# Layer one's edge stage of a two-layer graph network: pieces of two rows and one 256-column product per slot

## The edit

A piece has two rows instead of five, and a tile nine gathers instead of four: 18 slots per tile instead of 20. The scaled features and the attention products of a slot lie side by side in one buffer (`SW`, a ring of four), so that a slot has one product of 256 columns in place of two of 128. The scaled features are no longer written over the gathered ones; the ring of gathered pieces has eight buffers of two rows in place of six of five. Steps of `own` and `node`, four per tile, come at pieces 0, 2, 4 and 6 of a tile's nine (`unit`).

```diff
-PIECE = 5
-NQ = 4
+PIECE = 2
+NQ = 9
...
+def unit(g):
+
+    return 4 * (g // NQ) + g % NQ // 2 if g % NQ in (0, 2, 4, 6) else -8
...
+E_LOOP = E_END * NQ // 4 + 1
...
-        GB = [take(PIECE, RW) for _ in range(6)]
+        MK = h16(take(NPIECE // 2))
+        GB = [take(PIECE, RW) for _ in range(8)]
...
-        UW += [take(PIECE, 128) for _ in range(2)]
+        SW = [take(PIECE, 256) for _ in range(4)]
         OHW = [take(PIECE, 128) for _ in range(3)]
...
             def gath0(g):
                 t, i = g // NQ, g % NQ
                 waitn(e, "e_ti", t + 1)
-                waitn(e, "e_d", g - 5)
-                e.indirect_dma_start(out=GB[g % 6].rearrange("p a b -> p (a b)"), out_offset=None, in_=runs_m,
-                                     in_offset=bass.IndirectOffsetOnAxis(ap=TI[:, t, i:i + 1], axis=1)).then_inc(S(f"e_g{g % 6}"), 16)
+                waitn(e, "e_u", g - 7)
+                e.indirect_dma_start(out=GB[g % 8].rearrange("p a b -> p (a b)"), out_offset=None, in_=runs_m,
+                                     in_offset=bass.IndirectOffsetOnAxis(ap=TI[:, t, i:i + 1], axis=1)).then_inc(S(f"e_g{g % 8}"), 16)
...
             def weigh(g):
-                waitn(e, f"e_g{g % 6}", 16 * (g // 6 + 1))
+                waitn(e, f"e_g{g % 8}", 16 * (g // 8 + 1))
+                waitn(e, "e_d", g - 3)
                 for s in range(PIECE):
-                    v = GB[g % 6][:, s, :]
-                    a = e.activation(v[:, 0:128], v[:, 0:128], ACT.Copy, scale=v[:, FW + 1:FW + 2])
+                    v = GB[g % 8][:, s, :]
+                    a = e.activation(SW[g % 4][:, s, 0:128], v[:, 0:128], ACT.Copy, scale=v[:, FW + 1:FW + 2])
...
-            for g in range(E_END):
+            for g in range(E_LOOP):
                 if g < NGA:
                     edge0(g)
-                for j, o in owned(g):
+                for j, o in owned(unit(g)):
                     own(j, o)
-                for p, o in dense(g, AT_B):
+                for p, o in dense(unit(g), AT_B):
                     node(p, o)
...
                 for s in range(PIECE):
                     first, end = (i == s == 0), (i == NQ - 1 and s == PIECE - 1)
-                    e.matmul(AC(p)[:, h, 0:128], OHW[g % 3][:, s, :], GB[g % 6][:, s, 0:128], start=first, stop=False)
-                    m = e.matmul(AC(p)[:, h, 128:256], OHW[g % 3][:, s, :], UW[g % 3][:, s, :], start=False, stop=end)
+                    m = e.matmul(AC(p)[:, h, :], OHW[g % 3][:, s, :], SW[g % 4][:, s, :], start=first, stop=end)
...
             def ready(g):
-                v, t, b5 = GB[g % 6], g // NQ, [128, PIECE, 128]
-                waitn(e, f"e_g{g % 6}", 16 * (g // 6 + 1))
+                v, t, b5 = GB[g % 8], g // NQ, [128, PIECE, 128]
+                waitn(e, f"e_g{g % 8}", 16 * (g // 8 + 1))
                 waitn(e, "e_d", g - 2)
                 waitn(e, "e_it", t + 1)
                 e.tensor_tensor(OHW[g % 3], IT[t % 3].unsqueeze(1).to_broadcast(b5), v[:, :, FW].unsqueeze(2).to_broadcast(b5),
                                 ALU.is_equal).then_inc(S("e_oh"), 1)
                 waitn(e, "e_sw", g + 1)
-                e.tensor_tensor(UW[g % 3].rearrange("p s (h d) -> p s h d", h=4), v[:, :, 0:128].rearrange("p s (h d) -> p s h d", h=4),
+                e.tensor_tensor(SW[g % 4][:, :, 128:256].rearrange("p s (h d) -> p s h d", h=4),
+                                SW[g % 4][:, :, 0:128].rearrange("p s (h d) -> p s h d", h=4),
                                 v[:, :, 128:FW].unsqueeze(3).to_broadcast([128, PIECE, 4, 32]), ALU.mult).then_inc(S("e_u"), 1)
```

More of the change, by code:

```diff
@@ L90 @@
 SHARED.update({"g_" + n: ("b_" + m, 2 * NP) for n, m in (("n1", "nm"), ("b1", "bn"), ("a1", "ag"))})
-SHARED.update({f"f_g{g + 4}": (f"e_g{g}", 16 * ((NGA - g + 5) // 6)) for g in range(4)})
+SHARED.update({f"f_g{g + 4}": (f"e_g{g}", 16 * ((NGA - g + 7) // 8)) for g in range(4)})
 SHARED.update({"e_" + n: ("s_" + m, NB) for n, m in (("d", "val"), ("u", "u"), ("oh", "q"), ("it", "c"), ("mk", "oc"), ("ix", "od"), ("ti", "df"))})
@@ L233, in gnn @@
         tabs = sb("tabs", [128, 3 * NGT * 4])
-        scr = sb("scr", [128, 5008])
+        scr = sb("scr", [128, 5104])
         has = sb("has", [128, NT])
@@ L358, in gnn @@
         t5, q5 = take(1), take(NQ)
-        MK = h16(take(NPIECE // 2))
         def twos(v):
@@ L394, in gnn @@
         X0 = [take(2, 256) for _ in range(2)]
-        GB = [take(PIECE, RW) for _ in range(6)]
+        MK = h16(take(NPIECE // 2))
+        GB = [take(PIECE, RW) for _ in range(8)]
         US = take(2, 128)
         SQ0 = take(2, 128)
-        UW = [take(PIECE, 128)]
-        take(8192 - 7732)
+        take(8192 - 5792)
         X1 = [take(2, 256) for _ in range(2)]
@@ L677, in _ @@
             e.memset(tpad[:, :, 0:COLS - 1], -2.0).then_inc(S("s_tp"), 1)
-            for k in range(4):
+            for k in range(NQ):
                 e.wait_ge(s_const, 16)
@@ L1166, in index @@
                 for i in range(NQ):
-                    v = PS[6][:, 8 * (t % 2) + 2 * i:8 * (t % 2) + 2 * i + 1]
+                    v = PS[6][:, 64 + 32 * (t % 2) + 2 * i:64 + 32 * (t % 2) + 2 * i + 1]
                     k = MK[0:NB, 128 * i:128 * (i + 1)]
@@ L1573, in index @@
                 waitn(e, "e_ix", t + 1)
-                e.tensor_tensor(TI[:, t, :], PS[6][:, 8 * (t % 2):8 * (t % 2) + 8].rearrange("p (a b) -> p a b", b=2)[:, :, 0], q5, ALU.add)\
+                e.tensor_tensor(TI[:, t, :], PS[6][:, 64 + 32 * (t % 2):64 + 32 * (t % 2) + 2 * NQ].rearrange("p (a b) -> p a b", b=2)[:, :, 0], q5, ALU.add)\
                  .then_inc(S("e_ti"), 1)
-            e.wait_ge(S("s_i5"), 4)
+            e.wait_ge(S("s_i5"), NQ)
             e.wait_ge(S("s_ex"), 6 * NB)
@@ L1672, in node @@
                 if o == 0:
-                    waitn(e, "e_d", 8 * (p + 1))
+                    waitn(e, "e_d", 2 * NQ * (p + 1))
                     waitn(e, "d_as", p + 1)
```

## What the kernel has to compute

```python
edge_index = jnp.stack([src, dst])
x = _layernorm(x + gnn0(x, src, dst, edge_weight, W, b, att, scale, offset))
x = _layernorm(x + gnn1(x, edge_index, W_msg, b_msg, W_upd, b_upd, gamma, beta))

def gnn0(feat_in, row, col, adj_vals, W, b, att, scale, offset):     # 4 heads of 32
    feat = relu(einsum('nd,ohdk->ohnk', feat_in, W) + b[:, :, None, :])
    feat_self, feat_nei = feat[0], feat[1]
    att_s = leaky(einsum('hnk,hk->hn', feat_self, a_self))
    att_n = leaky(einsum('hnk,hk->hn', feat_nei, a_neigh))
    edge_w = (att_s[:, row] + att_n[:, col]) * adj_vals
    msgs = edge_w[..., None] * feat_nei[:, col, :]
    agg = segment_sum(msgs, row, num_segments=N)
    # then feat_self and agg are normalised per head, scaled, joined to 256 columns
```

## Where the time went without the edit

| | before |
|---|---|
| median of 3 runs | 4436.8 us (4433.5 to 4443.49) |
| profiled execution | 4438.74 us, span 4436.0 us |
| mean granted TensorE clock, share of full speed | 0.977 |
| PE (TensorE) busy | 3958.8 us, 89% |
| DVE (VectorE) busy | 3435.7 us, 77% |
| ACT (ScalarE) busy | 2796.6 us, 63% |
| POOL (GpSimd) busy | 2660.9 us, 60% |
| HBM read / written | 548.22 / 193.43 MB |

### Its profile

The page is one execution under the profiler, slowest core; times in us unless marked ns, Lnnn a source line. Parts: engine busy times, 40 slices in busy tenths (PEclk is TensorE's granted clock), DMA queues, the critical chain, the costliest instruction groups (busy, mean ns, idle before and its releaser), DMA issues.

```text
span 4436.0 us, 91507 instructions
## 1 busy us (share of the span) xinstructions
PE 3958.8 (89%) x29127; PEld 3399.4 (77%) x29127; DVE 3435.7 (77%) x7626; ACT 2796.6 (63%) x7220; POOL 2660.9 (60%) x2816
## 2 busy tenths in 40 slices
PE   3999999989999999999988888888888888888886
PEld 2999999989998999998976666666666666666665
DVE  7787888868888888888865777777777777777776
ACT  3666777766666666666645666666666666666664
POOL 2665677743333333333317777777777777777774
PEclk9999999999999999999998999999999999999998
DMA  4555444445555555555545566556666655656555
GB/s 120 171 178 186 161 160 160 160 180 173 168 170 172 170 171 170 169 167 170 169 123 169 174 173 177 176 171 180 173 173 176 177 171 176 178 174 176 177 173 117
DMA packets 374991, 746.15 MB, mean 168 GB/s; under 512 B 59379, under 2 KB 214845, under 8 KB 374489
## 3 DMA queue, kind: packets, MB, share of 16 engines
q0 software_dynamic: 113952, 357.63, 29.2%
q1 hardware_dynamic: 260569, 382.64, 26.2%
HBM read 548.22 MB, written 193.43 MB: 167 GB/s over the span
## 4 chain that ended last, share of the span: by engine, by line
PE 53%; POOL 30%; issue 10%; DMA 3%; DVE 3%; ACT 1%; DVEq 0%; SPq 0%; ACTq 0%; POOLq 0%
POOL arena L749 30%; PE ps L1225 10%; PE ps L1226 10%; PE ps L1076 10%; PE ps L1207 6%; PE ps L1066 2%; PE ps L1082 2%; PE ps L1136 2%; PE ps L1106 2%; DMA arena<-d_p,tabs 2%; PE ps L1147 2%; PE ps L1248 1%; PE ps L1259 1%; PE ps L1061 1%; PE ps L1277 1%
## 5 line engine op out<-in xcount | busy, mean ns | idle before, releaser
L749 POOL DMA_INDIRECT arena<-d_p,tabs x1628 | 1562.7, 960 | 545.5 <-issue 490.2
L1248 PE MATMUL ps<-arena 128*128 128x256 f32 x3256 | 889.8, 404 | 187.3 <-DVE big L1761 182.7
L735 POOL DMA_INDIRECT arena<-d_m,scr x392 | 486.8, 1242 | 836.4 <-PE ps L1226 660.5
L1259 PE MATMUL ps<-big,scr 128*128 x3256 | 814.4, 388 | 168.5 <-DVE arena L1771 157.2
L1248 PEld LDWEIGHTS ps<-arena 128*128 128x128 f32 x3256 | 600.0, 196 | 427.8 <-DVE big L1761 219.1
L1034 ACT ACTIVATE arena<-arena 128x1024 f32<-128x1024 f32 x407 | 430.2, 1057 | 724.6 <-DVE arena L1771 723.9
L1259 PEld LDWEIGHTS ps<-big,scr 128*128 128x128 f32 x3256 | 614.2, 193 | 305.4 <-issue 222.3
L1761 DVE SCALAR_TENSOR_TENSOR big<-big,tabs,ps 128x256 f32 x1628 | 773.6, 475 | 90.8 <-DVE big L1761 83.4
L1771 DVE TENSOR_TENSOR arena<-arena,ps 128x512 f32<-128x512 f32 x814 | 522.5, 682 | 379.8 <-DMA arena<-d_p,tabs 365.0
L1225 PE MATMUL ps<-arena,scr 128*128 128x128 f32 x3920 | 777.5, 280 | 2.1 <-DVE arena L1617 2.1
L921 ACT ACTIVATE arena<-arena 128x128 f32<-128x128 f32 x1960 | 605.9, 390 | 20.9 <-DMA arena<-d_m,scr 20.9
(11 more groups left out here) (280 smaller groups left out, 6110.7 us busy)
## 6 DMA issues: line engine op xcount, KB each, us to landing
arena<-d_loc SPq DMA_DIRECT2D x407, 256.0 KB, 3.8
d_m<-arena SPq DMA_DIRECT2D x108, 603.0 KB, 2.9
d_m<-arena SPq DMA_DIRECT2D x108, 469.0 KB, 2.9
arena<-d_p,tabs POOLq DMA_INDIRECT x1628, 3.4
arena<-in_xT_dram SPq DMA_DIRECT2D x96, 256.0 KB, 3.8
d_xp<-arena SPq DMA_DIRECT2D x49, 256.0 KB, 2.1
arena<-d_xp SPq DMA_DIRECT2D x49, 256.0 KB, 3.4
d_x<-arena SPq DMA_DIRECT2D x49, 256.0 KB, 2.2
```

Of the source, the lines that this page charges most:

```text
L735: e.indirect_dma_start(out=GB[g % 6].rearrange("p a b -> p (a b)"), out_offset=None, in_=runs_m, in_offset=bass.IndirectOffsetOnAxis(ap=TI ...
L749: e.indirect_dma_start(out=G1[j % 8][:, k, :], out_offset=None, in_=d_p, in_offset=bass.IndirectOffsetOnAxis(ap=tabS[:, j, k:k + 1], axis= ...
L1248: m = e.matmul(turn(H, AB)[:, k * 256:k * 256 + 256], OH1[(j - 2) % 4][:, 2 * h + k, :], G1[(j - 2) % 8][:, 2 * h + k, :], start=True, sto ...
L1259: m = e.matmul(turn(H, QB)[:, k * 256:k * 256 + 256], OT1[j % 2][:, 2 * h + k, :], big[:, ts[2 * h + k] + 1, :], start=True, stop=True)
```

## Timing with the edit

The kernel now needs 1.4% more time.

| | before | changed |
|---|---|---|
| median | 4435.15 us (6 runs, 4429.65 to 4443.49) | 4495.97 us (6 runs, 4491.23 to 4501.02) |
| ratio | | 1.0136, 95% interval 1.0123 to 1.0149 |
| profiled span | 4436.0 us | 4495.5 us |
| TensorE busy | 3958.8 us | 3903.8 us |
| GpSimd busy | 2660.9 us | 3061.2 us |

The kernel became 61 us slower, and the loss lies in this stage: from its first gather to its last it takes 1380.8 us, where it took 1311.8, 69 us more. Some 8 us come back behind the stage, which I did not follow up.

A forecast was written before the change was run, and what follows sets the result against it. TensorE was taken to bound the stage; its 12.75 us a tile plus a little stalling made 13.25, 0.35 less than before, times 98 tiles 34 us less: 4403 us, range 4345 to 4485, chance 0.56 for faster.

The forecast's parts named there:

- TensorE's work per tile: Layer-one stage, TensorE: products 1.1 us less, ten further index products about 0.25 us more; about 12.75 us a tile, from 13.6.
- VectorE: Layer-one stage, VectorE: eighteen 256-element operations at 0.35 us for eight at 0.74, wider mask 0.7 more; about 11.7 a tile.
- GpSimd: Layer-one stage, GpSimd: nine gathers instead of four, estimated at 1.4 us each, 12.6 us a tile.
- The rival: Layer-one stage: gathers stay at 1.56 us issue to issue, GpSimd sets 14.0 us a tile, 4476 us; slower had chance 0.34.
- the long gathers: GpSimd: long gathers started while VectorE's equality operation ran, which gets shorter; hence 1.4 us each, not 1.56.
- The stalls: Buffers between engines hold six slots, not fifteen; TensorE stalls a little, making 13.25 us a tile, up from 12.75.

## Afterwards

### Why the prediction was wrong: the work was right, the slack was not

The main cause: VectorE prepares pieces for TensorE, one piece per gather, and the buffers let it be only a fixed number of pieces ahead. With pieces of two rows (slots) in place of five, this lead is worth less than half of what it was in work, and TensorE sits idle for 72 of 850 us in the middle of the stage where it had been idle for none. The change does shorten TensorE's work. Giving the lead back, with six buffers instead of three for the one-hot matrices (the one-hot ring), six instead of four for the scaled features and attention products (the product ring), and VectorE reading the index products at piece 6 of a tile instead of piece 2, brought TensorE back to 850 of 850 us and the kernel from 4496.0 to 4362.7 us, against 4440.3 us of the kernel before beside it.

- **TensorE's work per tile** was forecast to fall from 13.6 to 12.75 us: eighteen products of 256 columns at 0.43 us for forty of 128 at 0.22, and ten more small index products. With TensorE full it was 12.7 us (850 us for 67.0 tiles). This step held.
- **VectorE** was forecast at 11.7 us a tile, by taking 0.35 us as the pitch of a 256-element operation. Measured: 678.9 us for 59.8 tiles, 11.4. It held, and it was never full.
- **GpSimd** was forecast at 12.6 us a tile, 1.4 us per gather. In the changed kernel a gather takes 0.99 us with at least 0.30 us behind the one before, 11.6 a tile. The rival, a gather every 1.56 us and so 14.0 us a tile, came near the measured 14.2 by accident: GpSimd was idle for 316 of the 850 us, 211 of them waiting for VectorE to free a buffer, and with deeper rings and the later reading the same nine gathers fitted in 12.7 us a tile. The forecast laid the long gathers of the kernel before to the one-hot comparison that ran at their start. By the trace they end with the attention product that follows it (the last section); this changed the size of the term, which never set the time.
- **The stalls** are the step that failed. I had written that the buffers held six slots where they held fifteen, and put 0.5 us a tile on it (12.75 to 13.25), with no working behind it. They cost 14.2 - 12.7 = 1.5 us a tile. This term accounts for the miss: one microsecond more on each of 98 tiles turns the forecast 34 us less into some 64 us more, and measured were 61. Part of it came from a bound that the forecast did not name at all, VectorE's reading of the index products: read later, with nothing else changed, it gave 43 us back.

What I should have read from the trace of before: the long runs on each engine that do not scale with the pieces. TensorE's four products of 256 columns of a `node` step (eight records) take 1.73 us in one run, and VectorE's steps between two pieces up to 2.4 us. Three pieces of five slots are 3 x 5 x 0.445 = 6.7 us of TensorE's work, well over either; three pieces of two slots are 3 x 2 x 0.433 = 2.6 us, about one such run of VectorE's. These sums are a reading after the fact; the runs show which bounds cost time, not how deep a ring has to be. And the one-hot ring was not the only bound: VectorE's reading of the index products at piece 2, right behind TensorE's making them at piece 1, is a second one in pieces. In the profile before, it shows as waits of up to 1.8 us (engine and line, what it waited for, us in total, times, longest) that cost TensorE nothing:

```profile
DVE scr L1574 <- PE ps L1170: 65.1, 62, 1.8
```

In the changed kernel with the deeper rings VectorE waited there for up to 4.2 us, and TensorE still had 45 us of idle time in the stretch. Only with both bounds widened did TensorE stay full: 52 us came back by the rings alone, 43 by the later reading alone, 133 by both.

The product ring was not a bound while the other two stood: at six pieces instead of four, alone, the kernel took 4495.95 us, although ScalarE had waited 318 us in the stretch for a free product buffer. The largest wait of the profile was not one that set the time. The one-hot ring alone at six pieces gave all that both rings gave (4444.07 against 4443.48 us). Whether four product buffers would do once the index products are read later is open: with the one-hot ring alone at six, VectorE already waited 35.7 of the 850 us for ScalarE's scaling.

The Trainium skill says in "Perfetto Trace Analysis", section "Optimization Strategy", that one gap repeating on the engine that should be saturated can mean that there is no room in SBUF or PSUM for the next tile, by the number of buffers or the size of the tiles. The trace agrees, with the number of buffers as the cause of part of the gaps: TensorE's gaps behind the attention product came 60 times in the 850 us, 68.3 us in all, and with both rings deeper 41.6 us of them were left. The rest went with the order of one read, with no further buffer.

Not settled: how much of the 77.7 us gained over the kernel before belongs to 18 slots instead of 20, and how much to the one product of 256 columns. From the traces, two products of 128 columns take 0.445 us and one of 256 takes 0.433; that puts 21 us a kernel (18 x 0.012 x 98) on the product, as an estimate that no run isolated.

### What to carry to other kernels

When the unit of work gets smaller, count every ring in time of the consumer's work, not in units, and compare it with the longest run of other work in any engine's queue; a ring that was ample can become the bound. Look as well for handshakes a fixed number of units apart (a small result that another engine reads one unit later): they bound the lead like a ring does, and stay hidden behind the shallower of the two. Start from the idle time of the engine that should be full and follow it back, not from the largest wait: the 318 us of ScalarE set nothing, and VectorE's stop that did was printed as "issue", 121.5 us. Nor does a wait have to shrink for time to come back: with the later reading alone that stop stayed at 123.2 us, and the kernel took 43 us less.

### What the runs showed of the hardware

The time of a gather's issue follows what VectorE runs near its end. In the kernel before, a gather takes 0.94 us when nothing holds it, and 124 of the 250 that start between 1200 and 2050 us take more than 1.0, up to 2.57. Nearly all of them start during or just ahead of the one-hot comparison of 640 elements (L1614), but they do not end with it:

```profile
1301.58 2.41 POOL L735 DMA_INDIRECT arena<-d_m,scr  x1 [1.73 <-PE ps L1226]
...
1303.48 0.42 DVE L1709 TENSOR_TENSOR arena<-arena 128x256 f32<-128x256 f32 x1
...
1308.15 0.83 DVE L1614 TENSOR_TENSOR scr<-scr,arena 128x640 f32<-128x640 f32 x1
1308.59 1.22 POOL L735 DMA_INDIRECT arena<-d_m,scr  x1 [3.35 <-DVE scr L1574]
1308.89 0.82 DVE L1617 TENSOR_TENSOR scr<-arena 128x640 f32<-128x640 f32 x1
...
1326.10 0.94 POOL L735 DMA_INDIRECT arena<-d_m,scr  x1 [3.08 <-PE ps L1226]
1326.59 0.82 DVE L1614 TENSOR_TENSOR scr<-scr,arena 128x640 f32<-128x640 f32 x1
```

The second gather ends at 1309.81 us, 0.10 us after the attention product (L1617, to 1309.71). The first ends at 1303.99, 0.09 us after an addition of the `node` steps (L1709, to 1303.90). The third would end in the middle of a comparison, and is not held. So it is throughout the stretch: of the 124 long gathers 92 end 0.07 to 0.10 us after an attention product and 31 as soon after L1709. Where the product was running 0.85 us after a gather's start, 122 of 123 were long; where the comparison was, 1 of 32.

In the changed kernel, with comparisons and products of 256 elements, the mean fell from 1242 to 1000 ns over the stage, though there are more than twice as many gathers and VectorE is busy with comparisons and products for 743 us, where it was for 643. The size of a gathered piece does not show in the issue: the shortest gathers take 0.94 us in both kernels. With the deeper rings gathers under a comparison are long too (90 of 135 with the later reading), so what sets the two operations apart in the kernel before stays open. This is an observation from the traces; no run isolated it.

The Trainium skill says in "SBUF — State Buffer", section "SBUF: two separate sides", that VectorE and GpSimd share a port pair which the one that starts first holds for its whole instruction: VectorE in a two-port mode or, against a GpSimd operation that reads SBUF, with two inputs there. It adds that GpSimd can't write its DMA descriptors while VectorE runs an operation in a two-port mode. The product and L1709, which read two operands in SBUF, fit such a lock, with gathers that end 0.07 to 0.10 us behind them. The comparison of the kernel before reads two operands there as well and does not fit it: 31 of 32 gathers were not held.
